# Second scores half of each unit issued ahead of the maxima's transposes, and query copies of units 1 to 8 moved to ScalarE

## The diff under test

In each unit's turn, the second half of the first pass for the unit two ahead is issued right after the first `values`, ahead of `max_stack` and the third piece of `scores_b`; before, it stood behind both. The constant that says from which unit on ScalarE makes the query copies goes from 9 to 1, so that VectorE makes none.

```diff
-ACT_FROM = 9
+ACT_FROM = 1
...
                 if q >= 0:
                     values(q, r)
+                if i + LEAD < UNITS:
+                    scores_a(i + LEAD, 1)
                 if i + 1 < UNITS:
                     max_stack(i + 1)
                 scores_b(i, 2)
-                if i + LEAD < UNITS:
-                    scores_a(i + LEAD, 1)
                 scores_b(i, 3)
                 if q >= 0:
                     values(q, r + 1)
```

## The computation

```python
# B, S, C, D = 2, 256, 512, 128; 16 heads of 8
q = _split_heads(_layernorm(x) @ Wq.T + bq)
k = _split_heads(ctx @ Wk.T + bk)
v = _split_heads(ctx @ Wv.T + bv)
scores = jnp.einsum('bhqd,bhkd->bhqk', q, k) * scale
attn = jax.nn.softmax(scores, axis=-1)
out = jnp.einsum('bhqk,bhkd->bhqd', attn, v)
```

## The kernel as it stood

| | before |
|---|---|
| median of 3 runs (lowest, highest) | 91.15 us (90.0, 91.17) |
| profiled execution, its span | 90.3 us, 88.3 us |
| TensorE matmul busy | 77.0 us, 87% |
| VectorE busy | 66.4 us, 75% |
| ScalarE busy | 57.7 us, 65% |
| GpSimd busy | 44.2 us, 50% |
| row maxima, VectorE, 32 | 38.3 us, 1222 ns each |
| exponentials, ScalarE, 64 | 35.0 us, 597 ns each |
| query copies, ScalarE, 8 | 3.1 us, 385 ns each |

### Its profile

One profiled execution on the slowest core, in us unless ns is written; L12 is line 12 of the kernel. 1 busy time (PEld: TensorE's weight loads), 2 busy tenths in 40 slices (PEclk: granted clock), 3 DMA queues, 4 the chain that ended last, 5 costly groups with the idle time before them and its releaser, 6 DMA issues.

```text
span 88.3 us, 2083 instructions
## 1 busy us (share of the span) xinstructions
PE 77.0 (87%) x694; PEld 41.8 (47%) x696; DVE 66.4 (75%) x160; ACT 57.7 (65%) x120; POOL 44.2 (50%) x116
## 2 busy tenths in 40 slices
PE   4949599779799999999999999879898899999920
PEld 1238575233234342543425344234254698989910
DVE  3288579999999999898997779974634791558681
ACT  0053467466977779588997889897974664299200
POOL 6670888854576775666744631448200060722240
PEclk9999999999999999999999999999999999999999
DMA  1987999665626249062199970000000000000101
GB/s 28 290 271 146 317 395 195 123 133 112 122 59 119 59 58 121 14 119 59 33 132 252 369 288 9 0 0 0 0 0 7 0 0 0 0 4 0 33 30 59
DMA packets 14090, 8.74 MB, mean 99 GB/s; under 512 B 11648, under 2 KB 12672, under 8 KB 14080
## 3 DMA queue, kind: packets, MB, share of 16 engines
q1 hardware_dynamic: 13504, 8.02, 39.5%
q10 hardware_dynamic: 576, 0.60, 2.3%
HBM read 5.60 MB, written 0.26 MB: 66 GB/s over the span
## 4 chain that ended last, share of the span: by engine, by line
PE 54%; DVE 23%; ACT 8%; issue 6%; DMA 3%; POOL 2%; POOLq 1%; ACTq 0%; DVEq 0%
PE bankV L1014 12%; DVE nmax L674 12%; PE bankB L1002 9%; PE T L926 7%; PE pairA L977 5%; PE pairA L1063 5%; ACT pr L473 4%; DMA xs<-x_in 3%; PE pairA L1014 2%; PE bankB L1078 2%; PE pairA L1078 2%; PE bankV L1078 2%; ACT oT L428 2%; PE bankB L918 2%; PE bankB L1063 2%
## 5 line engine op out<-in xcount | busy, mean ns | idle before, releaser
L674 DVE TENSOR_REDUCE nmax<-pairA 128x2 f32<-128x1024 f32 x32 | 38.3, 1222 | 4.0 <-PE pairA L977 3.5
L473 ACT ACTIVATE pr<-bankB 128x512 f32<-128x512 f32 x64 | 35.0, 597 | 6.9 <-PE bankB L1002 6.3
L1002 PE MATMUL bankB<-qB,kT 64*128 64x256 bf16 x128 | 21.0, 272 | 1.3 <-ACT pr L473 1.1
L1014 PE MATMUL bankV<-pr,vx 128*9 128x256 f32 x224 | 17.3, 381 | 0.4 <-ACT oT L428 0.4
L977 PE MATMUL pairA<-kT,qT 64*128 64x512 bf16 x64 | 16.6, 379 | 0.6 <-DMA kT<-kst 0.5
L1002 PEld LDWEIGHTS bankB<-qB,kT 64*128 64x128 bf16 x128 | 7.2, 94 | 11.3 <-issue 4.0
L322 POOL TENSOR_TENSOR rstd<-veps,half 128x2 f32<-128x2 f32 (+1 forms) x8 | 5.0, 627 | 13.5 <-DVE veps L612 8.4
L346 POOL CAST qst<-nmax 128x4 bf16<-128x4 f32 x14 | 2.8, 201 | 15.0 <-DVE nmax L674 15.0
L530 ACT ACTIVATE pr<-pairA,b1e 128x256 f32<-128x256 f32 x12 | 5.3, 465 | 2.4 <-PE pairA L1063 2.4
L1063 PE MATMUL pairA<-h2T,w1e 128*128 128x256 f32 x24 | 6.6, 384 | 0.0
L1014 PEld LDWEIGHTS bankV<-pr,vx 128*9 128x9 f32 x224 | 3.4, 88 | 6.1 <-issue 5.9
(11 more groups left out here) (155 smaller groups left out, 133.0 us busy)
## 6 DMA issues: line engine op xcount, KB each, us to landing
w1s<-w_in SPq DMA_DIRECT2D x4, 512.0 KB, 6.9
w2s<-w_in SPq DMA_DIRECT2D x4, 512.0 KB, 6.1
cT<-ctx_in SPq DMA_DIRECT2D x2, 256.0 KB, 4.2
w<-w_in ACTq DMA_DIRECT2D x2, 128.0 KB, 3.0
xs<-x_in SPq DMA_DIRECT2D x1, 256.0 KB, 3.0
out_dram<-yo SPq DMA_DIRECT2D x4, 64.0 KB, 1.6
row<-rows_in ACTq DMA_DIRECT2D x1, 197.0 KB, 3.8
row<-rows_in ACTq DMA_DIRECT2D x1, 128.0 KB, 4.3
```

What stands on the lines that cost most here:

```text
L473: nc.scalar.activation(pr[:, q % 2, (i % 2) * 2 + j, 2 * half_:2 * half_ + 2, :], bankB[k % 2][:, :].rearrange("p (t s) -> p t s", t=2), A ...
L674: nc.vector.reduce_max(nmax[:, i, t, :], pairA[c % PAIRS][:, :, :], axis=AX.X, negate=True).then_inc(a_read, 1)
L1002: last = nc.tensor.matmul(bankB[c % 2][:, t * S:(t + 1) * S], kT[rows, i, kt * P:(kt + 1) * P], qB[rows, i % RING, :], start=True, stop=True)
L1014: last = nc.tensor.matmul(bank[32 * n:32 * n + DK + 1, first:first + S], vx[:, b * KT + kt, 4 * quad + n, :], pr[:, q % 2, n, kt, :], star ...
```

## On the chip

New time over old: 1.036, so slower.

The changed kernel took 94.05 us (median of 4 runs, 93.14 to 94.13), the kernel before 90.64 (90.00 to 91.17) in runs beside it: a ratio of 1.036, 95% interval 1.025 to 1.047. It is slower, as forecast, but 94.05 us is 2.9 us over the 91.15 that the forecast started from, where the forecast had 1.6, and lies above the range of 91.0 to 93.8. What the two profiled runs differ by at the start is therefore counted apart.

The account below looks back on a forecast made before the run. The prediction took ScalarE's loop through scores, values, transposes, copy and exponentials to bound the units. Unit losses of 1.2 to 2.0 us and two 0.2 us gains were stated; it summed 91.15 + 1.6 to about 92.7 us, range 91.0 to 93.8.

Parts of the forecast that it names:

- the loop, and ScalarE's part in it: Attention units, about 20 to 56 us: 2.70 us whichever engine copies queries; after the change the loop avoids VectorE's maxima.
- ScalarE's idle 0.47 us: Per unit with VectorE copying: ScalarE idles 0.47 us after 2.24 us of exponentials; a 0.38 us copy fills most of it.
- the price of the half, 0.21 us: Ahead of the maxima's transposes: the moved first-pass half takes 0.21 us, adding 0.13 to 0.21 us to each unit.
- forecast of 2.85 to 2.9 us for a unit: Roughly nine or ten units, third to eleventh: 2.70 us each grows to about 2.85 to 2.9, costing 1.2 to 2.0 us.
- the wait that hid something: Before the transposes: GpSimd's late maxima might hide a few hundredths of a us, giving the low end per unit.
- The way to about 90.0 us: Rival, no separate chance given: the transposes' wait for GpSimd absorbs the whole half; units fall to 2.62 us.
- the gains at both ends: Start: about 0.2 us gained as VectorE loses one copy on the path; late units may win 0.2 us back.
- its 1.6 us: Whole kernel: the net loss added to 91.15 us to reach about 92.7 us.

## Looking back

### Why the direction was right and the size wrong

**What set the time.** The changed kernel took 94.05 us against 90.64, where 92.7 was forecast from 91.15. The main cause of the loss is the new order of issue alone. In this kernel a unit of the attention is a loop between two engines: ScalarE's last exponential frees a bank, TensorE computes the next piece of scores, multiplies values, transposes the maxima, ScalarE or VectorE copies the result, the next exponentials run. The change put half of the first pass (two matmuls) ahead of those transposes. The step from the values to the transposes grew from 0.60 to 0.87 us, every other step of the loop stayed as it was to 0.01 us, and a plain unit grew from 2.70 to 2.97. With the order changed and the copies left on VectorE, seven units took 21.23 us, as with the full change (21.22); with the copies moved and the old order they took 19.45, as before (19.45). The whole kernels: 93.08 us for the order alone and 91.15 for the copies alone, against 91.06 beside them.

**Right: the loop, and ScalarE's part in it.** The forecast read from the trace that units ran at the same 2.7 us whichever engine copied, that the copies would fit into ScalarE's idle 0.47 us, and that a unit's loop would no longer run through VectorE's maxima. All three held: the copies alone changed the time by 0.4%, with an interval of 0 to 0.8%, and in the changed kernel the transposes wait for TensorE's own work ahead of them.

**Wrong: the price of the half, 0.21 us.** The forecast added at most 0.21 us to a unit for the half; in its new place it takes 0.32. The figure came from the chain of waits of before, and from the half of the first pass that was not moved; the one that was moved stood at 0.22 us in that chain (41.29). Both stood between two pieces of the second pass. Timeline of before, around the moved half, and then of after:

```profile
43.72 0.28 PE L1002 MATMUL bankB<-qB,kT 64*128 64x256 bf16 x1
...
43.73 0.39 PE L977 MATMUL pairA<-kT,qT 64*128 64x512 bf16 x1
...
43.95 0.38 PE L977 MATMUL pairA<-kT,qT 64*128 64x512 bf16 x1
...
44.26 0.62 PE L1014 MATMUL bankV<-pr,vx 128*9 128x256 f32 x8
```

```profile
33.88 0.39 PE L977 MATMUL pairA<-kT,qT 64*128 64x512 bf16 x2
...
34.42 0.40 PE L1002 MATMUL bankB<-qB,kT 64*128 64x256 bf16 x4
...
34.74 0.62 PE L1014 MATMUL bankV<-pr,vx 128*9 128x256 f32 x8
```

The half (L977) and the pieces (L1002) use 64 of the array's 128 rows; the values (L1014) and the transposes use all of them. Before, the half's two matmuls ran 0.22 us apart, each beside a piece on the other rows, and half and pieces took 0.54 us together (43.72 to 44.26). After, the half stands by itself between values and transposes. Its two matmuls run side by side there (two in 0.39 us, where one takes 381 ns), so they still share the array, and the transposes nevertheless start 0.32 us behind them (33.88 to 34.20). The two pieces left behind also take 0.32 us (34.42 to 34.74). So the same 64-row work takes 0.54 us in one stretch and 0.64 in two: what the forecast left out is 0.10 us for a further stretch of 64-row matmuls between matmuls of all rows. With the half moved once more, into the stretch of the second piece and with its two matmuls in the other order, it added 0.22 us ahead of the transposes, the unit fell to 2.87 us, and the kernel to 91.84 us, where the full change took 93.54 on the same chip. So the forecast of 2.85 to 2.9 us for a unit describes a half that has no stretch of its own. That the 0.10 us belongs to the stretch is read from these traces; no run changed the number of stretches and nothing else.

The Trainium skill (TensorEngine Tiling (Array Packing), Key Properties) says that tiles of the array load and multiply in parallel, and that changing the tiling mode drains TensorE. The half's two matmuls side by side agree with the first, and the 0.10 us is in keeping with the second, but no run here measures a drain by itself.

**Right in kind, small: the wait that hid something.** The forecast allowed a few hundredths that the transposes spent waiting for GpSimd's maxima. What follows the values directly can start 0.55 us behind their start, as the half now does and the transposes did in the run with the half ahead of the values; before, the transposes stood at 0.60, with GpSimd as what they waited for. Those 0.05 us are why 0.32 became 0.27 (0.87 − 0.60). The way to about 90.0 us that the forecast named, in which this wait takes up the whole half, had no more room than that.

**Wrong: the gains at both ends, and the sum.** The start was to give 0.2 us and the late units 0.2 back. From the first maximum to the transposes of unit 3 the kernel lost 0.27 us instead (11.67, then 11.94). With the copies alone it did gain 0.25 there (11.42), and with the order alone it lost 0.32 (11.99), so the new order took the gain away. From unit 10 to unit 15 the kernel lost 0.47 us: 0.28 between units 10 and 11 and 0.19 behind them. The chains of both kernels run there through the attention's own transposes and VectorE's sums too; that the longer path to the maxima's transposes delays those is read from the chains, not tested. The forecast's sum has a slip as well: its 1.6 us is the middle of the 1.2 to 2.0 for nine or ten units, and the two gains are not taken off it; with them it would have been 1.2.

The sum with the measured terms: 0.27 + 1.77 + 0.47 = 2.5 us from the first maximum to unit 15, where 1.6 was forecast for the whole kernel. Of the 3.8 us between the two profiled spans, 1.0 stood ahead of the first maximum, where the change does nothing, and 0.3 behind unit 15; the cause of these 0.3 is open.

**A second loop beside the first.** The idea behind moving the half can be read from the trace of before too. There the half came behind the transposes, VectorE's maximum waited for it, GpSimd's columns for the maximum, and the next transposes for GpSimd: they started at 43.50 us, 0.05 us behind the end of GpSimd's last instruction for them:

```profile
43.23 0.22 POOL L348 TENSOR_TENSOR qst<-nmax,qst 128x4 bf16<-128x4 f32 x1
```

That loop took 2.70 us and ScalarE's loop the same less the 0.05 us that the transposes waited. Shortening the one alone could win no more than those 0.05 us a unit, and the change paid 0.32 for it in the other. That the two are tied is read from the trace; no run shortened one of them without touching the other.

### What to carry to other kernels

Before moving work to an earlier place in an engine's queue, write down every loop that passes through that place, with its steps in microseconds; a loop without slack grows by all that is put into it, even when each of its engines still has idle time. Price a matmul that uses part of the array by its neighbours: what the chain shows for it among others of its kind (0.21 to 0.22 us here) isn't its price between matmuls that use the whole array (0.32). And where two loops are about equally long, relieving one is worth almost nothing until the other is shortened.

### What the runs showed of the hardware that was not expected

The 1 us at the start. The trace of after shows the granted clock at 1.00 through the first 10 us, but the projections there ran slower than before. Timeline of before, of after, and of the run with the first values moved behind the third piece of the second pass. Under the last two stands the clock of that stretch (from:to, length, busy time of PE, PEld, DVE, ACT and POOL, clock, DMA share, GB/s).

```profile
7.44 0.61 PE L939 MATMUL bankB<-w,hT 128*128 128x128 f32 x4
```

```profile
8.26 1.06 PE L939 MATMUL bankB<-w,hT 128*128 128x128 f32 x4
```

```profile
8.00:9.00 1.00, 1.00 (x7) 1.00 (x6) 0.81 (x2) 0.38 (x1) 0.00 (x0) 1.00 0.83 205
```

```profile
8.28 1.06 PE L939 MATMUL bankB<-w,hT 128*128 128x128 f32 x4
```

```profile
8.00:9.00 1.00, 1.00 (x6) 1.00 (x6) 0.86 (x2) 0.38 (x1) 0.00 (x0) 0.50 1.01 209
```

Four projections took 1.06 us in place of 0.61. In the run with the values moved, the record shows a granted clock of 0.50 for that stretch, the lower of TensorE's two levels (1.2 GHz), and the same 1.06 us; in after the same 1.06 us stand under a recorded clock of 1.00. The times of the matmuls, not the clock's row, tell of the slow start. The Trainium skill (TensorE: Matmul & The Clock Gate, Part 1) warns that the clock's trace events have been seen to be unreliable on trn2; these rows agree. What makes the start slow in one execution and not in another stays open.
